# Attention on eight cores: score and exponent matmuls with full-height operands, five slots for two heads each

## The chip, the cores and the metric

One Trainium2 chip, eight cores, each on its own two of the sixteen batch elements. The metric is the device time of the slowest core in microseconds, from launch to end. Nothing is exchanged between the cores; they share the memory of the chip.

## The reference

Four residual stages over `x` of 16 x 256 x 512; the third is the one that the change touches. Cut to it:

```python
x = x + tanh(g_xattn[0]) * L0_xattn(ctx, ctx, layernorm(x), ssm_kernel, D, 8)
x = x + tanh(g_ffn[0])   * L0_ffn(layernorm(x), ...)          # shared and routed experts ("moe")
x = x + tanh(g_xattn[1]) * L1_xattn(layernorm(x), ctx, mask, mask, Wq, bq, Wk, bk, Wv, bv)
x = x + tanh(g_ffn[1])   * L1_ffn(layernorm(x), gate_up_proj, down_proj)

def L1_xattn(target, source, target_mask, source_mask, Wq, bq, Wk, bk, Wv, bv):
    q, k, v = W @ (target | source | source) + b      # 16 heads of 16 rows, 512 columns
    dot = einsum('bhdt,bhds->bhts', q, k) / sqrt(16)
    mask = target_mask[..., None] * source_mask[..., None, :]
    dot = mask * dot - (1 - mask) * 1e6
    amap = softmax(dot) * mask
    return einsum('bhts,bhds->bhdt', amap, v)
```

## The kernel before

Per core there are 2 x 16 heads. Two heads are a **unit** (16 units); four heads, two units, are a group (8 groups). A head's 512 x 512 scores are four matmuls of 128 x 512 (k = 0..3), so a unit has eight score matmuls, S (`att_psS`, L1392), alternately of its two heads. DVE takes the negated maximum of each row of each (L1426). When a unit's eight are done, PE turns the maxima (L1323, `att_psM`), ACT copies them to `mrow` (L1246), and a small DMA, `maxima_in`, puts them as one more row under the queries. Then the product is computed again the other way round with that row in it: eight exponent matmuls, B (`att_psB`, L1354), of which ACT takes the exponential (L1294). AV (`att_psO`, L1313) multiplies by the values: four heads at once, each in its own 32 columns of the array. S and B each rotate through three PSUM tiles: S number n waits for the maxima of n - 3, B for the exponential of its own n - 3.

The operands of S and B lie in `qk`. A head has 52 rows: high, low and high parts of 16 rows, three rows for mask and bias, and the maxima. The first head of a unit has partitions 0 to 51, the second 64 to 115, and both lie side by side in a slot of queries and keys (`rows_of`). There are eight slots. The heads are read with their 52 rows alone:

```python
pe.matmul(psS[n % 3][:], rows_of(j)[:, u % SLOTS, 0, k * P:(k + 1) * P], rows_of(j)[:, u % SLOTS, 1, :], ...)
```

The order on PE is written out: S(n), then B(n - 19). As 19 is odd, the B behind each S is of the other head. AV follows the B with i = 3 and i = 7 of each unit from the third on (once per four S and four B, here called a **half** of a unit), and the turn of the maxima stands ahead of the third S of a unit. Of each two units there are four halves, two of them with a turn.

SyncE (SP) issues every DMA, in one written order. `fill` brings a head pair's queries and keys from `att_lay` in memory, where the moe phase and the attention's own projections spill them. The keys of units 4 to 7 are fetched during the moe phase, those of 0 to 3 after its last sum, the queries of 1 to 7 after the queries of the first batch element are spilled; those of unit 0 come straight from the projection (`straight`). In the loop, the slot of a unit that is through is filled at steps i = 0 and i = 4 of the next unit's B matmuls, and weights of the last phase are loaded at the other steps (`load`).

Of the kernel before, what the change touches and what calls it, by code (L numbers as in the profile page):

```python
# [7 lines left out]
F32 = mybir.dt.float32  # L8
F32R = mybir.dt.float32r
# [3 lines left out]
P = 128  # L13
CORES = 8
B = 16
BC = B // CORES
C = 256
L = 512
KC = C // P
# [16 lines left out]
FC = 3  # L36
# [4 lines left out]
AH = 16  # L41
HD = 16
# [4 lines left out]
HI, MASK, MAX = 0, 3 * HD, 3 * HD + 3  # L47
QROWS = MAX + 1
# [510 lines left out]
def moe_phase(nc, sem, s, d, m, lay, rows2, mrows):  # L559
# [9 lines left out]
    with ExitStack() as ctx:  # L569
        sb = lambda n, sh, dt=F32: ctx.enter_context(nc.sbuf_tensor(f"moe_{n}", sh, dt))  # L570
# [80 lines left out]
        def gpsimd(pool):  # L651
# [13 lines left out]
            for j in range(FC, CHUNKS):  # L665
                u, c = divmod(j, FC)
                if c == 0:
# [304 lines left out]
def attention_phase(nc, sem, s, d, m, lay, rows2, out, moe):  # L972
# [6 lines left out]

    SLOTS = 8  # L980
    BEHIND = 19
# [8 lines left out]
    f = {}  # L990
    with ExitStack() as both:
# [11 lines left out]
        with ExitStack() as ctx:  # L1003
# [3 lines left out]
            va = sb("va", [P, BC, LB, AH, 2 * HD])  # L1007
            qk = sb("qk", [P, SLOTS, 2, L], F32R)
            bv = sb("bv", [P, C]); mcg = sb("mcg", [P, BC, LB])
# [25 lines left out]

        rows_of = lambda head: qk[head * P // 2:head * P // 2 + QROWS]

        T = ROWT
        EXPERT_SUMS = T * MU

        def fill(eng, u, sides=slice(0, 2), heads=range(2)):

            b, pair = divmod(u, AH // 2)
            j, within = divmod(pair, AH // 2 // KC)
            for o in range(sides.start, sides.stop):
                eng.wait_ge(s["lay_out"][b, o, j], 16 * 3)
            for head in heads:
                eng.dma_start(rows_of(head)[:, u % SLOTS, sides].bitcast(F32),
                              bass.AP(tensor=lay.tensor, offset=((b * 2 + sides.start) * QROWS * AH + 2 * pair + head) * L,
                                      ap=[[AH * L, QROWS], [QROWS * AH * L, sides.stop - sides.start], [1, L]])).then_inc(fill_in[u % SLOTS], 16)  # L1050

        queries, keys = slice(0, 1), slice(1, 2)

        def maxima_in(eng, u):

            eng.wait_ge(mcopy_ok, u + 1)
            eng.dma_start(qk[MAX:MAX + P // 2 + 1:P // 2, u % SLOTS, 0, :].bitcast(F32), mrow[:, u % 2, :].bitcast(F32)).then_inc(max_in[u % 2], 16)

        @block.sync
        def _(sp):  # L1060
# [3 lines left out]
            for b in range(BC):  # L1064
                for j in range(KC):
                    sp.wait_ge(s["lay_out"][b, 1, j], 16 * 3)
            for u in range(SLOTS // 2, SLOTS):
                fill(sp, u, keys)
# [5 lines left out]
            def straight(head, row, part):  # L1074
                sp.dma_start(rows_of(head)[row * HD:(row + 1) * HD, 0, 0, :].bitcast(F32), part[head:P:AH // KC, 0, :].bitcast(F32)).then_inc(fill_in[0], 16)

            rows(0)
            rows(1)
            sp.wait_ge(s["down_ok"], EXPERT_SUMS)
            for u in range(SLOTS // 2):  # L1080
                fill(sp, u, keys)
            for head in range(2):
                sp.dma_start(rows_of(head)[MASK:QROWS, 0, 0, :].bitcast(F32), lay[0, 0, MASK:QROWS, head, :]).then_inc(fill_in[0], 16)
            rows(2)
# [13 lines left out]
            for u in range(1, SLOTS):  # L1098
                fill(sp, u, queries)
            maxima_in(sp, 0)  # L1100
            for j in range(KC):
# [45 lines left out]
            for e in range(UNITS):  # L1147
                for i in (0, 2, 4, 6):
# [11 lines left out]
                    if i in (0, 4) and 0 < e < UNITS - SLOTS + 1:  # L1160
                        fill(sp, e - 1 + SLOTS, heads=(i // 4,))
                    elif e >= 2 and n < FE + 6 * LB:
                        if n == 0:
                            for j in range(KC):
                                sp.wait_ge(s["lay_out"][1, 0, j], 16 * 3)
                        load(n)
                        n += 1
            for g in range(UNITS // 2 - 4, BY_DMA):
                store(g)
            ffn["sync"](sp)  # L1170

        @block.gpsimd
# [127 lines left out]
        def _(pe):  # L1300
# [41 lines left out]
            def exponents(n):  # L1342
# [35 lines left out]
            for n in range(8 * UNITS + BEHIND):  # L1378
# [5 lines left out]
                if u < UNITS:  # L1384
                    k, j = divmod(i, 2)
                    if i == 0:
                        pe.wait_ge(fill_in[u % SLOTS], 16 * ((10 if u % SLOTS == 0 else 4) + 2 * (u // SLOTS)))
# [17 lines left out]
        def _(dve):  # L1405
            moe["vector"](dve)

            def invert(g):
# [382 lines left out]
```

## Time and profile before

| | us |
|---|---|
| median of two runs | 432.13 (430.73 to 433.54) |
| the profiled execution | 430.08 |
| span of its slowest core, 6 | 428.4 |
| spans of the other cores | 414.7 to 425.6 |
| PE busy, core 6 | 364.7 (85%) |
| DVE, ACT, POOL busy, core 6 | 277.3, 176.6, 165.3 |

The span runs from the first to the last instruction of a core. The 1.7 us between it and the time of the same execution lie outside it. Of core 6 the attention's S and B matmuls take the stretch from 247 us to 364 us, between the moe phase and the last one. The granted clock is given as a share of 2.4 GHz: 1.00 is that, 0.50 is 1.2 GHz. PE's busy time is modelled, and a matmul's record is longer than its share of a stream; the distance between starts tells the pace.

### The profile page before, as it was taken

To read this page: it belongs to the slowest core of one execution; us is meant where nothing else is said; L and a number is where in the kernel's file an instruction comes from. 1 tells how busy PE (TensorE), PEld (TensorE's weight loads), DVE (VectorE), ACT (ScalarE), POOL (GpSimd) and SP (SyncE) were. 2 spreads that over 40 slices of the span, in tenths; PEclk is the share of its full clock that TensorE was granted. 3 is DMA by queue.
4 is the path that set the end of the run, shared out by engine and by line. 5 is a ranking of instruction groups with operands and counts; after the bars stand their busy time and mean duration, and the time that the engine had idled before them with its cause. 6 is when DMAs were issued, how large, how long until landed. Compare 5 with 4: busy or idle time off the path is not lost.

```text
span 428.4 us, 5278 instructions; the slowest of 8 cores (414.7 to 428.4 us)
## 1 busy us (share of the span) xinstructions
PE 364.7 (85%) x1692; PEld 250.4 (58%) x1692; DVE 277.3 (65%) x462; ACT 176.6 (41%) x318; POOL 165.3 (39%) x152
## 2 busy tenths in 40 slices
PE   1496869577989999999999969998898798859796
PEld 1395758465878888888888824432333222347584
DVE  3576899986853627173444669768887752778572
ACT  2152311014432424240340426757876656626070
POOL 4457477621910313031220590001442285336631
PEclk9997698698999999999999975569999878969899
DMA  6899695230495384520131486345667730355031
GB/s 146 176 198 252 203 250 107 76 147 9 141 357 121 113 217 127 201 94 0 37 131 49 150 244 191 98 121 137 161 175 184 183 99 28 119 200 192 5 147 51
DMA packets 27925, 60.36 MB, mean 141 GB/s; under 512 B 5100, under 2 KB 5356, under 8 KB 27126
## 3 DMA queue, kind: packets, MB, share of 16 engines
q1 hardware_dynamic: 26026, 55.20, 45.2%
q10 hardware_dynamic: 1872, 4.82, 4.0%
q8 instruction: 14, 0.23, 0.2%
q14 instruction: 13, 0.11, 0.1%
HBM read 50.49 MB, written 9.08 MB: 139 GB/s over the span
## 4 chain that ended last, share of the span: by engine, by line
PE 57%; DVE 5%; DMA 4%; POOL 4%; SPq 2%; ACT 1%; issue 1%; ACTq 0%; POOLq 0%; DVEq 0%
PE att_psS L1392 8%; PE att_psO L1313 6%; PE moe_psD L768 3%; PE att_psB L1354 3%; PE moe_psD L767 3%; PE moe_psD L769 3%; PE moe_psG L767 3%; PE moe_psG L768 3%; PE moe_psU L769 3%; PE moe_psG L769 3%; PE moe_psU L767 3%; PE moe_psU L768 3%; DMA att_qk<-att_mrow 3%; DVE att_nmax L1426 2%; POOL cwb L661 2%; PE att_psS L1313 1%
## 5 line engine op out<-in xcount | busy, mean ns | idle before, releaser
L1426 DVE TENSOR_REDUCE att_nmax<-att_psS 128x1 f32<-128x512 f32 x128 | 79.6, 681 | 27.1 <-PE att_psS L1392 26.8
L1294 ACT ACTIVATE att_pt<-att_psB 128x512 f32<-128x512 f32 x128 | 68.9, 595 | 33.1 <-PE att_psB L1354 24.2
L390 PE MATMUL mix_psY<-mix_kv,mix_skew 128*128 128x288 f32 (+3 forms) x256 | 55.4, 383 | 15.2 <-DMA mix_skew<-taps_pad 10.7
L1392 PE MATMUL att_psS<-att_qk 52*128 52x512 f32 x128 | 57.5, 548 | 5.6 <-DMA att_qk<-att_lay 3.1
L390 PEld LDWEIGHTS mix_psY<-mix_kv,mix_skew 128*128 128x128 f32 x256 | 49.0, 229 | 21.8 <-issue 13.7
L1354 PE MATMUL att_psB<-att_qk 52*128 52x512 f32 x128 | 56.6, 540 | 4.2 <-DMA att_qk<-att_mrow 2.8
L1392 PEld LDWEIGHTS att_psS<-att_qk 52*128 52x128 f32 x128 | 25.9, 224 | 45.0 <-DVE att_nmax L1426 31.5
L670 POOL TENSOR_TENSOR moe_hid<-moe_hid,cwb 128x512 f32<-128x512 f32 x12 | 19.0, 1590 | 82.4 <-DVE moe_hid L895 61.3
L895 DVE TENSOR_TENSOR moe_hid<-moe_psU,moe_act_g 128x512 f32<-128x512 f32 x15 | 10.3, 690 | 49.9 <-issue 31.1
L1313 PE MATMUL att_psO<-att_pt,att_va 128*32 128x512 f32 x224 | 33.9, 684 | 0.8 <-ACT att_pt L1294 0.5
L1354 PEld LDWEIGHTS att_psB<-att_qk 52*128 52x128 f32 x128 | 24.6, 216 | 16.8 <-ACT att_pt L1294 10.8
L726 ACT ACTIVATE moe_act_g<-moe_psG 128x512 f32<-128x512 f32 x15 | 8.8, 597 | 59.3 <-PE moe_psG L769 59.3
L286 POOL TENSOR_TENSOR mix_zs<-mix_z 128x352 f32<-128x352 f32 x24 | 22.3, 932 | 26.3 <-DVE mix_z L491 26.3
L1202 POOL TENSOR_TENSOR att_yo<-att_osb,mbc 128x512 f32<-128x512 f32 x5 | 6.4, 1275 | 56.2 <-ACT att_osb L1255 34.1
L1513 POOL TENSOR_TENSOR ffn_dn_lo<-ffn_dn_raw,ffn_dn_hi 128x512 fp32r<-128x512 f32 x12 | 19.3, 1645 | 10.6 <-ACT ffn_dn_hi L1533 10.6
L486 DVE TENSOR_TENSOR mix_z<-mix_psY,mix_qq 128x256 f32<-128x256 f32 x32 | 13.3, 414 | 11.0 <-PE mix_psY L390 7.7
L362 ACT ACTIVATE mix_oc<-mix_o 128x256 f32<-128x256 f32 x8 | 3.3, 413 | 40.8 <-DVE mix_o L507 40.8
L503 DVE TENSOR_REDUCE mix_o<-mix_zs 128x88 f32<-128x352 f32 x24 | 17.8, 746 | 2.9 <-ACT mix_oc L362 2.9
L768 PE MATMUL moe_psD<-moe_dn_lo,moe_h_hi 128*128 128x512 f32 x48 | 19.2, 399 | 0.0
L767 PE MATMUL moe_psD<-moe_dn_hi,moe_h_hi 128*128 128x512 f32 x48 | 18.9, 394 | 0.0
L769 PE MATMUL moe_psD<-moe_dn_hi,moe_h_lo 128*128 128x512 f32 x48 | 18.8, 392 | 0.0
L1650 DVE TENSOR_TENSOR ffn_gu_lo<-ffn_gu_raw,ffn_gu_hi 128x1024 fp32r<-128x1024 f32 x12 | 17.5, 1488 | 0.4 <-ACT ffn_gu_hi L1520 0.3
(280 smaller groups left out, 823.9 us busy)
## 6 DMA issues: line engine op xcount, KB each, us to landing
mix_skew<-taps_pad SPq DMA_DIRECT2D x32, 256.0 KB, 6.1
gu_raw<-in_moe_gu SPq DMA_DIRECT2D x4, 1536.0 KB, 7.1
ffn_gu_raw<-in_ffn_gu SPq DMA_DIRECT2D x16, 256.0 KB, 4.5
ffn_gu_raw<-in_ffn_gu SPq DMA_DIRECT2D x8, 512.0 KB, 5.9
moe_dn_raw<-in_moe_dn SPq DMA_DIRECT2D x5, 768.0 KB, 4.5
att_qk<-att_lay SPq DMA_DIRECT2D x16, 208.0 KB
att_qk<-att_lay SPq DMA_DIRECT2D x30, 104.0 KB
cwb<-cw_rows SPq DMA_DIRECT2D x12, 256.0 KB
```

Of the source, the lines that this page charges most:

```text
L286: pool.tensor_tensor(zs[:, h % RING], z[:, h % RING, :, 0:4, :], z[:, h % RING, :, 4:8, :], ALU.add).then_inc(half_ok, 1)
L390: mm = pe.matmul(psY[h % 4][:, lag * PAIRS:LB * PAIRS], skew[:, h % SKEWS, lag * P:(lag + 1) * P], kv[:, g % 2, h % QUAD, 0:LB - lag, :].r ...
L670: pool.tensor_tensor(hid[:, j % 2, :], hid[:, j % 2, :], cwb[:, u % 2, c, :], ALU.mult).then_inc(hid2_ok, 1)
L767: pe.matmul(o, w_hi, x_hi, start=first, stop=False)
L768: pe.matmul(o, w_hi, x_lo, start=False, stop=False)
L769: return pe.matmul(o, w_lo, x_hi, start=False, stop=last)
L1294: act.activation(pt[:, e % PTS, k, j, :], psB[(8 * e + i) % 3][:], ACT.Exp).then_inc(exp_ok, 1)
L1313: mm = pe.matmul(psOut(g)[2 * HD * h:2 * HD * (h + 1), :], va[:, b, k, h0 + h, :], pt[:, (2 * g + h // 2) % PTS, k, h % 2, :], start=(k == ...
L1354: pe.matmul(psB[n % 3][:], rows_of(j)[:, e % SLOTS, 1, k * P:(k + 1) * P], rows_of(j)[:, e % SLOTS, 0, :], start=True, stop=True).then_inc ...
L1392: pe.matmul(psS[n % 3][:], rows_of(j)[:, u % SLOTS, 0, k * P:(k + 1) * P], rows_of(j)[:, u % SLOTS, 1, :], start=True, stop=True).then_inc ...
L1426: dve.tensor_reduce(nmax[:, u % 2, j, k:k + 1], psS[n % 3][:], AX.X, ALU.max, negate=True).then_inc(max_ok, 1)
L1513: pool.tensor_tensor(part("dn_lo", e)[:, k, :], raw("dn", e)[:, k, :], part("dn_hi", e)[:, k, :], ALU.subtract).then_inc(dnlo_ok, 1)
```

## The change

S and B get operands of all 128 partitions. `qk` is now five slots of [128, side, head, 512]: both heads lie in partitions 0 to 51, each in a tile of its own, and the partitions below are set to zero once. The eight slots took 32 KB of a partition, the five take 40. `room(u)` gives unit u its slot, shifted by two. Three slots are zeroed by POOL inside the moe phase, two by DVE at its end (`empty`, `early_rooms`); a fill waits for that. A fill is now one DMA for both heads of one side, keys at i = 0 and queries at i = 4, with rows of 4 KB in place of 2 KB. In the loop a slot comes free at the same step as before, and is filled with the unit that is five ahead of the one that is through, in place of eight. Keys of units 0 to 2 are fetched early, of 3 and 4 with the queries. The 8192 bytes of `dynamic_dma_scratch_size` leave the room for it.

```diff
-    SLOTS = 8
+    SLOTS = 5
+    FIRST = 2
-            qk = sb("qk", [P, SLOTS, 2, L], F32R)
+            qk = sb("qk", [P, SLOTS, 2, 2, L], F32R)
-        rows_of = lambda head: qk[head * P // 2:head * P // 2 + QROWS]
+        room = lambda u: qk[:, (u + FIRST) % SLOTS]
+        zeros_ok = [sem(f"zeros_ok{i}") for i in range(SLOTS)]
+        empty = lambda eng, u: eng.memset(room(u).bitcast(F32), 0.0).then_inc(zeros_ok[u % SLOTS], 1)
...
-        def fill(eng, u, sides=slice(0, 2), heads=range(2)):
+        def fill(eng, u, o):
...
-            for head in heads:
-                eng.dma_start(rows_of(head)[:, u % SLOTS, sides].bitcast(F32),
...
+            eng.wait_ge(zeros_ok[u % SLOTS], 1)
+            eng.wait_ge(s["lay_out"][b, o, j], 16 * 3)
+            eng.dma_start(room(u)[0:QROWS, o].rearrange("p j l -> p (j l)").bitcast(F32),
+                          bass.AP(tensor=lay.tensor, offset=((b * 2 + o) * QROWS * AH + 2 * pair) * L,
+                                  ap=[[AH * L, QROWS], [1, 2 * L]])).then_inc(fill_in[u % SLOTS], 16)
...
-            for u in range(SLOTS // 2, SLOTS):
+            for u in range(SLOTS - FIRST):
                 fill(sp, u, keys)
...
-            sp.wait_ge(s["down_ok"], EXPERT_SUMS)
-            for u in range(SLOTS // 2):
-                fill(sp, u, keys)
...
             for u in range(1, SLOTS):
                 fill(sp, u, queries)
+                if u >= SLOTS - FIRST:
+                    fill(sp, u, keys)
...
                     if i in (0, 4) and 0 < e < UNITS - SLOTS + 1:
-                        fill(sp, e - 1 + SLOTS, heads=(i // 4,))
+                        fill(sp, e - 1 + SLOTS, keys if i == 0 else queries)
...
-                pe.matmul(psB[n % 3][:], rows_of(j)[:, e % SLOTS, 1, k * P:(k + 1) * P], rows_of(j)[:, e % SLOTS, 0, :],
+                pe.matmul(psB[n % 3][:], room(e)[:, 1, j, k * P:(k + 1) * P], room(e)[:, 0, j, :],
...
-                    pe.matmul(psS[n % 3][:], rows_of(j)[:, u % SLOTS, 0, k * P:(k + 1) * P], rows_of(j)[:, u % SLOTS, 1, :],
+                    pe.matmul(psS[n % 3][:], room(u)[:, 0, j, k * P:(k + 1) * P], room(u)[:, 1, j, :],
...
             moe["vector"](dve)
+            dve.wait_ge(s["down_ok"], EXPERT_SUMS)
+            for u in range(SLOTS - FIRST, SLOTS):
+                empty(dve, u)
```

On PE the order of instructions is the same; only the height of S and B is another. It is SP's order that moves. At the start of the attention, from the fetch of the bias to the first maxima (the first of it before, the second now; `att_lay` is the spilled queries and keys, `gu_hi` and `gu_lo` hold the projected queries, `rows` is memory for x):

```order
L1062 DMA att_bv<-in_b_v 128x256
L1048 DMA att_qk<-att_lay 52x512 x8
L1072 DMA rows<-x 128x512 x2
L1048 DMA att_qk<-att_lay 52x512 x8
L1083 DMA att_qk<-att_lay 4x512 x2
L1072 DMA rows<-x 128x512 x2
...
L1097 DMA att_mcol<-in_mask_t 128x8
L1048 DMA att_qk<-att_lay 52x512 x14
L1057 DMA att_qk<-att_mrow 2x4x128
```

```order
L1066 DMA att_bv<-in_b_v 128x256
L1052 DMA att_qk<-att_lay 52x1024 x3
L1076 DMA rows<-x 128x512 x2
L1083 DMA att_qk<-att_lay 4x1024
L1076 DMA rows<-x 128x512 x2
...
L1097 DMA att_mcol<-in_mask_t 128x8
L1052 DMA att_qk<-att_lay 52x1024 x6
L1061 DMA att_qk<-att_mrow 1x8x128
```

Of the thirty fill issues there nine are left. Second, SP at the ninth and tenth unit of B, before and now, where the loop of fills used to end:

```order
L1057 DMA att_qk<-att_mrow 2x4x128
L1141 DMA ffn_gu_raw<-in_ffn_gu 128x512
L1130 DMA ffn_xa<-att_yo 4x4x512 x4
L1141 DMA ffn_gu_raw<-in_ffn_gu 128x512 x3
L1057 DMA att_qk<-att_mrow 2x4x128
```

```order
L1061 DMA att_qk<-att_mrow 1x8x128
L1052 DMA att_qk<-att_lay 52x1024
L1132 DMA ffn_xa<-att_yo 4x4x512 x4
L1143 DMA ffn_gu_raw<-in_ffn_gu 128x512
L1052 DMA att_qk<-att_lay 52x1024
L1143 DMA ffn_gu_raw<-in_ffn_gu 128x512
L1061 DMA att_qk<-att_mrow 1x8x128
```

Three more units have two fills each in the loop, and the weight loads that stood in their place move back by about a unit. On POOL and DVE the zeroing is new (POOL, in the moe phase):

```order
L672 TENSOR_TENSOR moe_hid<-moe_hid,cwb 128x512 x3
L1041 MEMSET att_qk 128x2048 x3
L672 TENSOR_TENSOR moe_hid<-moe_hid,cwb 128x512 x9
```

On DVE two such instructions stand between the last one of the moe phase and the first maximum.

## Rows read from the trace of the kernel before

**Rows 1.** The page, slices of the span: granted clock in tenths.
```profile
PEclk9997698698999999999999975569999878969899
```
**Rows 2.** Core 6, busy time of each engine in a stretch.
```profile
255.00:271.70 16.70, 16.70 (x51) 7.95 (x49) 16.15 (x28) 10.91 (x23) 1.42 (x3) 0.50 0.56 172
```
**Rows 3.** Core 6, the maxima (L1426) alone: length, DVE busy (count), clock.
```profile
271.70:285.70 14.00, 8.38 (x14) 0.50 0.39 106
285.70:337.00 51.30, 41.84 (x68) 1.00 0.63 160
337.00:347.20 10.20, 5.27 (x9) 0.67 0.72 185
```
**Rows 4.** Core 6, timeline of PE over two halves: start, length, instruction.
```profile
291.54 0.49 PE L1392 MATMUL att_psS<-att_qk 52*128 52x512 f32 x1
...
294.44 0.50 PE L1392 MATMUL att_psS<-att_qk 52*128 52x512 f32 x1
294.45 0.72 PE L1354 MATMUL att_psB<-att_qk 52*128 52x512 f32 x2
...
295.72 0.49 PE L1392 MATMUL att_psS<-att_qk 52*128 52x512 f32 x1 [0.31 <-DVE att_nmax L1426]
...
296.15 1.07 PE L1313 MATMUL att_psO<-att_pt,att_va 128*32 128x512 f32 x8
297.14 0.50 PE L1392 MATMUL att_psS<-att_qk 52*128 52x512 f32 x1
```
**Rows 5.** Core 0, PE in the moe phase: full-height stream with four turns in it.
```profile
112.52 0.40 PE L769 MATMUL moe_psU<-zhi,gu_lo 128*128 128x512 f32 x1
112.76 0.60 PE L780 MATMUL moe_psD<-ident,moe_cw 128*8 128x128 f32 x4
...
113.42 0.40 PE L768 MATMUL moe_psG<-zlo,gu_hi 128*128 128x512 f32 x1
```
**Rows 6.** Core 6, PE at the end of the attention: B, then turns of full height.
```profile
359.56 0.50 PE L1354 MATMUL att_psB<-att_qk 52*128 52x512 f32 x1
359.99 0.66 PE L1332 MATMUL att_psS<-ident,att_osb 128*128 128x128 f32 x4
```
**Rows 7.** Core 6, PE passes from full-height projections to the first S.
```profile
246.81 0.39 PE L118 MATMUL att_psM<-zhi,w_lo 128*128 128x512 f32 x1
247.13 0.73 PE L1392 MATMUL att_psS<-att_qk 52*128 52x512 f32 x3
```
**Rows 8.** Core 6, timeline of PE in the last phase, at the lower clock.
```profile
382.15 0.63 PE L1576 MATMUL ffn_psG<-ffn_gu_hi,ffn_zhi 128*128 128x512 f32 x1
382.58 0.63 PE L1577 MATMUL ffn_psG<-ffn_gu_lo,ffn_zhi 128*128 128x512 f32 x1
```
**Rows 9.** Core 6, busy time in two stretches of the last phase.
```profile
381.40:384.70 3.30, 3.30 (x9) 2.54 (x8) 3.13 (x6) 1.10 (x2) 0.55 (x1) 0.50 0.00 0
384.70:388.00 3.30, 3.30 (x18) 2.70 (x17) 1.43 (x4) 2.84 (x5) 0.00 (x0) 0.99 0.00 0
```
**Rows 10.** Core 6, timeline of ACT and its idle time before.
```profile
300.25 1.08 ACT L1294 ACTIVATE att_pt<-att_psB 128x512 f32<-128x512 f32 x2 [1.45 <-PE att_psO L1313]
```
**Rows 11.** Core 6, timeline of SP at the start of the attention.
```profile
250.32 6.17 SPq L1048 DMA_DIRECT2D att_qk<-att_lay  x14
```
**Rows 12.** Core 6, timeline of DVE there: the first maxima, idle time before.
```profile
247.67 4.87 DVE L1426 TENSOR_REDUCE att_nmax<-att_psS 128x1 f32<-128x512 f32 x8 [3.53 <-PE att_psS L1392]
255.19 1.29 DVE L1426 TENSOR_REDUCE att_nmax<-att_psS 128x1 f32<-128x512 f32 x2 [2.65 <-PE att_psS L1392]
```
**Rows 13.** Core 6, timeline of POOL: idle time in the moe phase, and a large memset.
```profile
158.73 1.60 POOL L670 TENSOR_TENSOR moe_hid<-moe_hid,cwb 128x512 f32<-128x512 f32 x1 [11.14 <-DVE moe_hid L895]
...
251.65 1.83 POOL L1191 MEMSET att_va<- 128x2048 f32 x1
```
**Rows 14.** Core 6, timeline of SP: the maxima's DMA of a late unit.
```profile
333.90 0.56 SPq L1057 DMA_DIRECT2D att_qk<-att_mrow  x1
```
**Rows 15.** Core 6, timeline of PE: the B that waits for it.
```profile
339.18 0.50 PE L1354 MATMUL att_psB<-att_qk 52*128 52x512 f32 x2 [1.79 <-DMA att_qk<-att_mrow]
```

More of the change, by code:

```diff
@@ L666, in gpsimd @@
                 u, c = divmod(j, FC)
+                if j == 2 * FC:
+                    m["early_rooms"](pool)
                 if c == 0:
@@ L1034, in attention_phase @@
         block = both.enter_context(nc.Block())
-        rows_of = lambda head: qk[head * P // 2:head * P // 2 + QROWS]
+        room = lambda u: qk[:, (u + FIRST) % SLOTS]
+        zeros_ok = [sem(f"zeros_ok{i}") for i in range(SLOTS)]
+        empty = lambda eng, u: eng.memset(room(u).bitcast(F32), 0.0).then_inc(zeros_ok[u % SLOTS], 1)
         T = ROWT
         EXPERT_SUMS = T * MU
-        def fill(eng, u, sides=slice(0, 2), heads=range(2)):
+        def fill(eng, u, o):
             b, pair = divmod(u, AH // 2)
             j, within = divmod(pair, AH // 2 // KC)
-            for o in range(sides.start, sides.stop):
-                eng.wait_ge(s["lay_out"][b, o, j], 16 * 3)
-            for head in heads:
-                eng.dma_start(rows_of(head)[:, u % SLOTS, sides].bitcast(F32),
-                              bass.AP(tensor=lay.tensor, offset=((b * 2 + sides.start) * QROWS * AH + 2 * pair + head) * L,
-                                      ap=[[AH * L, QROWS], [QROWS * AH * L, sides.stop - sides.start], [1, L]])).then_inc(fill_in[u % SLOTS], 16)
-        queries, keys = slice(0, 1), slice(1, 2)
+            eng.wait_ge(zeros_ok[u % SLOTS], 1)
[3 more added lines that the diff above has]
+                                  ap=[[AH * L, QROWS], [1, 2 * L]])).then_inc(fill_in[u % SLOTS], 16)
+        queries, keys = 0, 1
         def maxima_in(eng, u):
             eng.wait_ge(mcopy_ok, u + 1)
-            eng.dma_start(qk[MAX:MAX + P // 2 + 1:P // 2, u % SLOTS, 0, :].bitcast(F32), mrow[:, u % 2, :].bitcast(F32)).then_inc(max_in[u % 2], 16)
+            eng.dma_start(room(u)[MAX:MAX + 1, 0].bitcast(F32), mrow[:, u % 2, :].bitcast(F32)).then_inc(max_in[u % 2], 16)
         @block.sync
@@ L1074, in straight @@
             def straight(head, row, part):
-                sp.dma_start(rows_of(head)[row * HD:(row + 1) * HD, 0, 0, :].bitcast(F32), part[head:P:AH // KC, 0, :].bitcast(F32)).then_inc(fill_in[0], 16)
+                sp.dma_start(room(0)[row * HD:(row + 1) * HD, 0, head, :].bitcast(F32), part[head:P:AH // KC, 0, :].bitcast(F32)).then_inc(fill_in[0], 16)
             rows(0)
             rows(1)
-            sp.wait_ge(s["down_ok"], EXPERT_SUMS)
-            for u in range(SLOTS // 2):
-                fill(sp, u, keys)
-            for head in range(2):
-                sp.dma_start(rows_of(head)[MASK:QROWS, 0, 0, :].bitcast(F32), lay[0, 0, MASK:QROWS, head, :]).then_inc(fill_in[0], 16)
+            sp.dma_start(room(0)[MASK:QROWS, 0].bitcast(F32), lay[0, 0, MASK:QROWS, 0:2, :]).then_inc(fill_in[0], 16)
             rows(2)
@@ L1170, in _, with early_rooms @@
             ffn["sync"](sp)
+        def early_rooms(eng):
+            for b in range(BC):
+                for j in range(KC):
+                    eng.wait_ge(s["lay_out"][b, 1, j], 16 * 3)
+            for u in range(SLOTS - FIRST):
+                empty(eng, u)
+        m["early_rooms"] = early_rooms
         @block.gpsimd
@@ L1386, in _ @@
                     if i == 0:
-                        pe.wait_ge(fill_in[u % SLOTS], 16 * ((10 if u % SLOTS == 0 else 4) + 2 * (u // SLOTS)))
+                        pe.wait_ge(fill_in[u % SLOTS], 16 * ((8 if u % SLOTS == 0 else 2) + 2 * (u // SLOTS)))
                     if n < 2:
@@ L1784 @@
         maps.append({f"in_{k}": v for k, v in {**common, **{k: np.ascontiguousarray(v) for k, v in own.items()}}.items()})
-    nc = bacc.Bacc("TRN2", target_bir_lowering=False, num_devices=CORES)
+    nc = bacc.Bacc("TRN2", target_bir_lowering=False, num_devices=CORES, dynamic_dma_scratch_size=8192)
     d = {k[3:]: nc.dram_tensor(k, v.shape, mybir.dt.from_np(v.dtype), kind="ExternalInput").ap() for k, v in maps[0].items()}
```

## The prediction

> **What bounds the kernel now.** I read the granted clock over the span first, because a change of operand height can act on it. It is low in four slices from the 24th on, at 5 and 6 tenths [rows 1]: the first part of the attention, where 0.50 is 1.2 GHz. Next the busy time by stretch. From 255 to 271.7 us PE is busy for all of the 16.70 us, with half-height S and B, and the clock stays at 0.50 [rows 2]; it is back only from 285.7 [rows 3], after AV, which is of full height, has joined. What that costs is read from the count of maxima, eight to a unit. DVE begins one each 0.60 us when it is the bound: (4.87 - 0.68) / 7 from eight in a row; at 255 to 271.7 it does 27 in 16.7 us, so there it is the bound and the low clock costs next to nothing. With AV it makes 14 in 14.0 us at the low clock and 68 in 51.3 us at the high one, 1.00 against 0.754 each; the 9 in 10.2 us after 337 hold a wait and a second spell of low clock [rows 3]. So at the high clock a unit takes 8 x 0.754 = 6.03 us, and neither DVE (4.8) nor PE's own work fills it.
>
> What fills it is the loop in the timeline of PE. S and B start together at 294.44 and 294.45: two half-height matmuls, one in the upper and one in the lower half of the array, go at once. Three pairs go so, the fourth waits for DVE, AV starts 1.71 us after the first S, and the next S 0.99 us after AV: a half of 2.70 us [rows 4].
>
> **The pace at the high clock.** This is the term with most in it. At full height S and B can't go together. A stream of full-height matmuls starts one each 0.23 to 0.24 us (112.52 to 112.76) [rows 5]. Four S and four B are 8 x 0.23 = 1.84 us where the pairs took 1.71. That is only 0.13 more, for two reasons. The pairs waited for DVE at the fourth; serially the fourth S is due at 6 x 0.23 = 1.38, just after the 1.28 at which it started now (295.72). And the last matmul of a pair holds PE for 0.43 us before AV can start (295.72 to 296.15), not 0.23. The same 0.43 stands between a half-height B and a turn of full height and width (359.56 to 359.99) [rows 6], so it is the price of leaving the half-height mode, whatever follows: 0.20. Entering it costs 0.09: 0.32 us from a full matmul to the first S, against 0.23 [rows 7]. Both vanish. AV to S then is 0.90. Half: 1.84 + 0.90 = 2.74 against 2.70. In the two of four halves with a turn of the maxima, PE waits for DVE ahead of it today and takes 2.90 (291.54 to 294.44) [rows 4]; now 8 x 0.23 + 0.11 + 0.90 = 2.85 (four such turns take 0.43 us between the others [rows 5]). One half in four is held by ACT, whose exponentials wait until AV has freed their tile (1.45 us idle) [rows 10]. It is what is left of two units: 12.06 - 2.70 - 2 x 2.90 = 3.56; AV ends 0.09 earlier, so 3.47. Two units: 2.74 + 2 x 2.85 + 3.47 = 11.91 against 12.06. Less 0.07 a unit, for the 11 units that have S, B and AV: **-0.8 us**.
>
> What the trace of before doesn't show is a full-width, full-height matmul before or behind AV, which uses 32 columns. The nearest rows are the four turns of 8 columns amid full-width ones: 112.52, then 112.76 (0.24, a plain step), and from their start to the second matmul behind them 0.66, which is four turns of 0.107 and one step of 0.23 [rows 5]. So narrow columns cost no switch; I take none. The upper bound is the row-height price, 0.29 us in each of three halves of four, 0.44 a unit: +4.8 us in 11 units. The lower one is nothing.
>
> The Trainium skill, TensorEngine Tiling (Array Packing), Key Properties, says that a change of tiling mode, not just of tile, drains TensorE. For the rows of the array the trace agrees (0.20 and 0.09); for columns [rows 5] doesn't show it. By the rule the sum would take the upper bound, and it is a rival below.
>
> That the pairs run at once is seen in their starts [rows 4]. The Trainium skill, TensorE: Matmul & The Clock Gate, Why this matters for your kernels, wants operands of few rows put in different row groups for this very reason, so it speaks against the change; with nothing set against it, four more matmuls a half at 0.23 would be 0.92 in each of 22 halves, +20 us. The rows with the wait for DVE and the price of leaving the mode bring that to nothing.
>
> **The clock.** Full-height matmuls have raised it within reach: in the last phase PE runs them at a pace of 0.43 us at 1.2 GHz [rows 8], 3.3 us of that at 0.50, and the next 3.3 us are at 0.99 [rows 9]. The half-height ones did not in 16.7 us. Zeros in the lower rows make the operands full-height, and I take it that they act as such. Then the high clock is back by about 260 us. In 271.7 to 285.7 the 14 maxima then take 14 x 0.754 = 10.6 us: **-3.4 us**. In 255 to 271.7 only 27 x 0.02 = **-0.5 us** is to be had, as DVE is the bound. From 337 to 347.2, nine at 0.754 are 6.8, the wait for the maxima row is 1.8, and 1.6 is left to the clock; I count half: **-0.8 us**.
>
> **The DMAs.** After the queries are spilled SP issues 14 fills in 6.17 us, 0.44 each; now six. Unit 1 needs the first two, now one: **-0.4 us** of the wait behind the first eight maxima, where DVE stands idle for 2.65 us [rows 11, 12]. Eleven fills and the wait for the last moe sum before the projections go too, where SP waits for the projections anyway: nothing. SP's first row of maxima goes out some 3.5 us sooner, but the first B is late enough already.
>
> **The zeroing.** A room is 2048 columns. POOL takes 1.83 us for such a memset; three are 5.5 us and fall between two of its products where it is idle for 11.14 us [rows 13]. Nothing, and DVE, which needs POOL's next product, never sees it. On DVE two of them stand before the first maximum, behind 3.53 us of idle time [rows 12]. Bounds: half of POOL's time each or, by 512 columns in 0.60 us, 2.4 each, 4.8 together, which delays the first maxima by up to 1.3. Behind unit 0 there is the idle 2.65 us to take it up. Nothing.
>
> **Sum.** -0.8 - 3.4 - 0.5 - 0.8 - 0.4 = -5.9 us: span 428.4 to 422.5. With the 1.7 us outside it 424.2, against 430.08 of the profiled execution, which lies 0.5% under the median of the two runs; on the median's scale 424.2 x 432.13 / 430.08 = **426.2 us**. The other cores end at 425.6 or sooner and have the same terms, so core 6 stays the last or is replaced by one not later.
>
> **Rivals.**
> *More than that.* If the wait for the maxima row (1.8 us at 339) goes too, the other half of the low spell there (0.8) and half of the idle 2.65 behind unit 0 (1.3), the span is 418.6, the time 422.3. For it: fewer DMAs, with rows twice as long. Against: that wait is DMA latency, 333.90 to 339.18 is 5.3 us for 4 KB [rows 14, 15]. 0.17.
> *The drain for columns*, as above: +4.8, 431.0 us. Against it [rows 5]. 0.13.
> *Fills come late.* With five slots the queries are fetched nine steps before their first S: 9 x 0.754 = 6.8 us, where eight slots gave 33 steps. The 5.3 us of a tiny DMA in the busy stretch [rows 14, 15] and some 1.3 us for 208 KB at the 160 GB/s there [rows 3] are 6.6: just enough. At 1 us more for each of five fills, +5: 431. S stands ahead of B in PE's order, so a late fill would stop both. 0.12.
> *The clock stays low*, because zeros count for nothing. Then each S and B is 0.43 us, one behind the other: 0.86 a step where DVE needs 0.60. From the first B to the first AV 19 steps lose 0.26 each, 4.9 us; with AV a unit takes 16 x 0.43 and two AV of 2 x 0.90, 10.5 us in place of 8.0. The spell lasts two such units, +5.0, and, as its work takes longer, one more, +4.5 over the high clock. With +14.4 in place of -4.7 the time is 445 us, slower. It decides when B begins: if the clock is up by then nothing of it is left. Against it the low spells that ended after 3.3 us of full-height work [rows 9]; for it only that no row shows zeros. 0.10.
>
> **Chances.** My forecast 0.48, at 426.2 (421 to 429), and the four rivals as given. Range: leaving out the slow case and little else, 419 to 433. Faster by over 2% (below 423.5; two per cent is about what a measurement can tell here from no change): the first rival and a quarter of the forecast, 0.30. Slower (above 440.8): 0.10. Within: 0.60.
>
> **What would show it.** Clock: 1.00 from about 260 us, in place of 285.7. Pace: S and B start 0.23 apart, never together; 0.23 from B to AV, 0.90 from AV to S; 0.75 us per maximum in the stretch with AV. If B to AV is still 0.43, the column rival holds. Fills: waits of S for `att_lay` beyond the first. POOL's products of the moe phase at the same times. What would make me wrong: a pace set by something that the pairs hid, such as the longer weight loads of full height, or a core other than 6 that is held by its DMAs.

## The result and the profile after

The changed kernel takes 437.67 us in the median of 11 runs (435.18 to 442.2), the kernel before, over the same runs, 430.94: a ratio of 1.0195 (95%: 1.0149 to 1.0241). It is slower, by 1.5 to 2.4%; 426.2 was forecast, and the range ended at 433. In some executions of every kernel the cores of one die are granted a lower clock and take some per cent longer; the medians in this document are over all executions, the ratios over those without this. Its profiled execution took 437.25 us, with spans of 425.5 to 435.5 us; the slowest core is 4. The lines of the code have moved: S is now L1404, B L1366, AV L1325, the turn of the maxima L1335, the maxima L1441, a fill L1052, the copy of the reciprocals L1125.

Where the time went is read stage by stage. The starts of the maxima cut the attention into units on every core; the means over the eight cores, in us, of one profiled execution each (two kernels of the experiments stand beside them):

| stretch | before | changed | e12: changed, copy spread | e11: before, copy spread |
|---|---|---|---|---|
| start to first maximum | 243.7 | 244.8 | 243.9 | 243.7 |
| unit 0 | 7.0 | 6.8 | 6.9 | 6.7 |
| units 1 to 3 | 14.9 | 14.6 | 14.7 | 14.9 |
| units 4 to 6 | 20.9 | 18.6 | 18.6 | 21.0 |
| units 7 and 8 | 12.1 | 12.9 | 12.9 | 12.0 |
| units 9 to 14 | 40.5 | 48.7 | 41.4 | 36.3 |
| unit 15, to the last exponential | 22.2 | 22.4 | 21.7 | 22.1 |
| to the end | 60.0 | 61.1 | 60.2 | 60.0 |
| whole span, mean | 421.4 | 429.9 | 420.3 | 416.8 |

The gain is there, in units 1 to 6 (-2.6). Units 7 and 8, without a stall, have lost 0.8; units 9 to 14 have lost 8.1 (40.54 and 48.67 before rounding). Two stretches at the ends have lost some 1 us each.

**The clock.** The page's granted clock, in tenths:

```profile
PEclk9997969598999999999999959999999998979899
```

In place of the four low slices of [rows 1] from the 24th on there is one. By windows of core 4, the maxima alone (length, DVE busy and count, clock):

```profile
252.00:263.00 11.00, 8.02 (x14) 0.53 0.86 209
263.00:275.00 12.00, 12.00 (x22) 1.00 0.28 91
275.00:308.00 33.00, 25.49 (x42) 1.00 0.57 145
308.00:340.00 32.00, 19.19 (x31) 0.95 0.54 141
```

The clock is full from 263 us on. In [rows 3] the stretch with AV began at half of it. But at the full clock 42 maxima take 33.0 us here, 0.786 each, against 0.754 in [rows 3], and in the last window 31 take 32.0.

**The pace.** Core 4, timeline of PE over three halves, to be laid beside [rows 4]:

```profile
278.71 0.50 PE L1404 MATMUL att_psS<-att_qk 128*128 128x512 f32 x1
279.05 0.39 PE L1366 MATMUL att_psB<-att_qk 128*128 128x512 f32 x1
279.28 0.40 PE L1404 MATMUL att_psS<-att_qk 128*128 128x512 f32 x1
...
280.43 0.40 PE L1366 MATMUL att_psB<-att_qk 128*128 128x512 f32 x1
280.76 1.06 PE L1325 MATMUL att_psO<-att_pt,att_va 128*32 128x512 f32 x8
281.75 0.50 PE L1404 MATMUL att_psS<-att_qk 128*128 128x512 f32 x1
...
283.24 0.27 PE L1335 MATMUL att_psM<-ident,att_nmax 128*8 128x128 f32 x1
283.27 0.48 PE L1404 MATMUL att_psS<-att_qk 128*128 128x512 f32 x1
283.59 0.40 PE L1366 MATMUL att_psB<-att_qk 128*128 128x512 f32 x1
283.92 1.06 PE L1325 MATMUL att_psO<-att_pt,att_va 128*32 128x512 f32 x8
284.91 0.50 PE L1404 MATMUL att_psS<-att_qk 128*128 128x512 f32 x1
...
287.26 0.50 PE L1366 MATMUL att_psB<-att_qk 128*128 128x512 f32 x1 [0.28 <-ACT att_pt L1306]
287.83 1.06 PE L1325 MATMUL att_psO<-att_pt,att_va 128*32 128x512 f32 x8
288.83 0.50 PE L1404 MATMUL att_psS<-att_qk 128*128 128x512 f32 x1
```

Of the seven steps between S and B in the first half six are 0.22 to 0.24, as forecast. The other one, the first behind AV, is 0.34 (278.71 to 279.05); the last B to AV is 0.33 (280.43 to 280.76) and AV to S 0.99, where 0.23 and 0.90 were forecast. The half is 3.04 us, not 2.74: 0.10 too much at each of three places. The half with a turn is 3.16 (281.75 to 284.91), and the one held by ACT 3.92 (284.91 to 288.83). So the turn with its 8 columns adds 0.12, about the 0.11 that was forecast for its own work, and nothing like AV's 0.30.

**The fills.** Core 4, waits of PE from 240 to 380 us:

```profile
PE att_psS L1404 <- DMA att_qk<-att_lay: 9.7, 4, 4.1
PE att_psB L1366 <- DMA att_qk<-att_mrow: 2.1, 1, 2.1
```

In the kernel before, core 6, 240 to 380 us:

```profile
PE att_psS L1392 <- DMA att_qk<-att_lay: 3.1, 1, 3.1
PE att_psB L1354 <- DMA att_qk<-att_mrow: 2.8, 2, 1.8
```

In the mean of the cores the waits for fills rose from 2.4 to 9.0 us, those for the maxima's row fell from 3.5 to 1.0. Of the fills' waits the first, at unit 1, is the old one: this S starts 3.0 us behind the one ahead of it in the kernel before, 2.9 now. The three new ones are, on all eight cores, at units 10, 12 and 14: there S starts 3.0, 2.0 and 2.1 us later than by a plain step, in the mean. No odd unit waits. SP's timeline on core 4 tells why the even ones do:

```profile
300.36 0.43 SPq L1119 DMA_DIRECT2D att_rec_rows<-att_rden  x1
300.88 0.36 SPq L1052 DMA_DIRECT2D att_qk<-att_lay  x1
301.34 0.62 SPq L1112 DMA_DIRECT2D att_den<-att_osb  x1
302.01 0.48 SPq L1146 DMA_DIRECT2D ffn_dn_raw<-in_ffn_dn  x1
302.59 0.56 SPq L1125 DMA_DIRECT2D att_rec<-att_rec_rows  x1
303.24 0.46 SPq L1052 DMA_DIRECT2D att_qk<-att_lay  x1
```

Once in two units SP waits for the reciprocals, issues their copy to 128 partitions (`att_rec`, 256 KB) and only then the queries of unit 10. The updates of its semaphore tell on how many DMA engines that copy runs. It has five: one 0.4 us behind the end of its issue (303.57), too early for any data, and four from 310.56 to 311.68 us. So it runs on 4 engines and takes 9.1 us. A fill has fourteen, one early and thirteen behind it: 13 engines. Of the thirteen of unit 10's queries nine come by 308.36, and the last four at 311.46, 311.84, 312.17 and 312.71, behind those of the copy. It is so each time: at units 10, 12 and 14 of all eight cores, 24 fills, the last mark of the fill comes 0.4 to 1.0 us behind the last one of the copy, and S starts with it. The chain of waits has the fill behind it:

```profile
303.24 9.46 DMA att_qk<-att_lay
312.71 0.04 issue
312.75 0.50 PE att_psS L1404
```

The fill of unit 9 had landed 4.7 us after its issue. And a stall can cost more than its length. Core 4 behind this one (length, then busy time and count of PE, its weight loads, DVE, ACT and POOL, then clock and DMA):

```profile
313.80:317.20 3.40, 3.40 (x13) 1.09 (x12) 1.54 (x4) 0.49 (x2) 2.61 (x2) 0.50 0.37 100
317.20:330.00 12.80, 11.42 (x58) 5.78 (x57) 9.02 (x16) 8.96 (x19) 0.00 (x0) 1.00 0.44 119
```

PE has been idle for 4.11 us until 312.75, the clock is down to 0.50 from 313.8 on for 3.4 us, and AV takes 1.86 us in it (314.97 to 316.83) in place of 0.99.

### The profile page after: what moved, and what is told of

The parts are those of the page before. It is cut to its first block, busy times and chain, and to the rows that moved or that the text cites. A ratio compares the mean times of both kernels' runs of the same rounds, so it can differ in the third digit from the quotient of the medians.

```text
span 435.5 us, 5281 instructions; the slowest of 8 cores (425.5 to 435.5 us)
## 1 busy us (share of the span) xinstructions
PE 368.4 (85%) x1692; PEld 261.6 (60%) x1692; DVE 280.0 (64%) x464; ACT 176.9 (41%) x318; POOL 170.1 (39%) x155
## 4 chain that ended last, share of the span: by engine, by line
PE 56%; DMA 9%; POOL 4%; DVE 3%; SPq 2%; ACT 1%; issue 1%; ACTq 0%; POOLq 0%; DVEq 0%
PE att_psS L1404 7%; DMA att_qk<-att_lay 6%; PE att_psB L1366 6%; PE att_psO L1325 4%; PE moe_psD L770 3%; PE moe_psD L769 3%; PE moe_psD L771 3%; PE moe_psG L769 3%; PE moe_psG L770 3%; PE moe_psU L771 3%; PE moe_psU L769 3%; PE moe_psG L771 3%; PE moe_psU L770 3%; DMA att_qk<-att_mrow 2%; POOL cwb L661 1%; PE att_psS L1325 1%
## 5 line engine op out<-in xcount | busy, mean ns | idle before, releaser
L1441 DVE TENSOR_REDUCE att_nmax<-att_psS 128x1 f32<-128x512 f32 x128 | 79.3, 679 | 27.8 <-PE att_psS L1404 27.8
L1404 PE MATMUL att_psS<-att_qk 128*128 128x512 f32 x128 | 58.9, 477 | 11.2 <-DMA att_qk<-att_lay 9.7
L1366 PE MATMUL att_psB<-att_qk 128*128 128x512 f32 x128 | 52.3, 419 | 2.6 <-DMA att_qk<-att_mrow 2.1
L1404 PEld LDWEIGHTS att_psS<-att_qk 128*128 128x128 f32 x128 | 25.3, 199 | 46.3 <-DVE att_nmax L1441 28.1
L1366 PEld LDWEIGHTS att_psB<-att_qk 128*128 128x128 f32 x128 | 24.2, 192 | 15.9 <-ACT att_pt L1306 10.2
L1325 PE MATMUL att_psO<-att_pt,att_va 128*32 128x512 f32 x224 | 30.5, 620 | 0.8 <-ACT att_pt L1306 0.5
```

The costliest lines, as they stand in the source:

```text
L1325: mm = pe.matmul(psOut(g)[2 * HD * h:2 * HD * (h + 1), :], va[:, b, k, h0 + h, :], pt[:, (2 * g + h // 2) % PTS, k, h % 2, :], start=(k == ...
L1366: pe.matmul(psB[n % 3][:], room(e)[:, 1, j, k * P:(k + 1) * P], room(e)[:, 0, j, :], start=True, stop=True).then_inc(b_ok, 1)
L1404: pe.matmul(psS[n % 3][:], room(u)[:, 0, j, k * P:(k + 1) * P], room(u)[:, 1, j, :], start=True, stop=True).then_inc(s_ok, 1)
L1441: dve.tensor_reduce(nmax[:, u % 2, j, k:k + 1], psS[n % 3][:], AX.X, ALU.max, negate=True).then_inc(max_ok, 1)
```

## The experiments

The expectations name the theories. Times are medians; each ratio is against the kernel before on the same chip. The first four ran together.

**e1: the fills first.**

```diff
+                    if i in (0, 4) and 0 < e < UNITS - SLOTS + 1:
+                        fill(sp, e - 1 + SLOTS, keys if i == 0 else queries)
                     if i == 0 and e % 2 == 0 and 3 <= e // 2 < BY_DMA + 3:
                         factors(e // 2 - 3)
...
-                    if i in (0, 4) and 0 < e < UNITS - SLOTS + 1:
-                        fill(sp, e - 1 + SLOTS, keys if i == 0 else queries)
-                    elif e >= 2 and n < FE + 6 * LB:
+                    if not (i in (0, 4) and 0 < e < UNITS - SLOTS + 1) and e >= 2 and n < FE + 6 * LB:
```

> The changed kernel with one thing moved: at the steps i = 0 and i = 4 SP issues the fill of keys or queries ahead of the reciprocals' DMAs (factors, repeated), not behind them. In the changed kernel S waits for att_lay at the first matmul of units 10, 12 and 14, 7.1 us in the mean of the cores beyond the plain step, and these are the units whose queries are issued right behind the copy of the reciprocals to 128 partitions (att_rec). Theory A, the fills are late because that copy is ahead of them on the same DMA engines: the three waits fall below 1 us together, and the time to 431 (437.7 - 6.7). Theory B, nine steps are too few for any fill when the weights are loaded beside them: the waits stay above 4 us, the time above 435.

431.09 us, ratio 1.0024 (0.9981 to 1.0066). The waits at units 10, 12 and 14 fell from 7.1 us to 0.3, 0.2 and nothing, 0.5 together; 1.2 us are new at unit 13 and 0.3 at unit 15. Units 9 to 14 fell from 48.7 to 41.5. Theory A holds. Nine steps are enough for a fill that is not behind the copy, but for the 1.2 us at unit 13, whose cause was not looked for.

**e2: five slots, half height.** `SLOTS = 5` in the kernel before (in the last five of its eight slots, since the lower memory is in use during the moe phase; so the keys of unit 0 alone are fetched late).

> The kernel before, half-height operands, with five slots in use in place of eight, nothing else. Theory A (a short lead, with the copy of the reciprocals ahead): S waits for att_lay at units 10, 12 and 14 as in the changed kernel, 4 to 7 us together, the clock and the pace stay as before, the time is 435 to 438. Theory C, the waits come from full height, by its DMAs with rows of 4 KB and both heads at once: no such waits here, the time stays at 431.

437.35 us, ratio 1.0161 (1.0107 to 1.0215). Core 2, waits of PE:

```profile
PE att_psS L1392 <- DMA att_qk<-att_lay: 10.2, 4, 4.3
```

In the mean 9.4 us, the starts before units 10, 12 and 14 late by 4.7, 1.8 and 2.1. So the late fills come with the slots: with the height and the DMAs of before they are all there, and theory C is out. The clock is 0.50 behind the stalls here too, and PE's clock on the page has more low slices than before:

```profile
PEclk9998988688999999999999955799696598979999
```

**e3: 52 rows of the full-height tiles.**

```diff
-                pe.matmul(psB[n % 3][:], room(e)[:, 1, j, k * P:(k + 1) * P], room(e)[:, 0, j, :],
+                pe.matmul(psB[n % 3][:], room(e)[0:QROWS, 1, j, k * P:(k + 1) * P], room(e)[0:QROWS, 0, j, :],
```

and the same for S.

> The changed kernel with S and B reading only the 52 rows that hold data; layout, zeroing, slots and DMAs are those of the changed kernel, and both heads now use the same row group. Theory A, the rows of zeros count for the clock: the low spell lasts from about 250 to 285 us again, S and B run one after another at 0.43 us there, and the time is 443 to 450. Theory B, the shorter low spell has another cause (fewer DMAs, the order of the fills): the clock is up by 262 us as in the changed kernel, and the time is 436 to 440.

507.15 us, ratio 1.1652 (1.1563 to 1.1741), far beyond either theory: the low clock of theory A, but not for 35 us alone. The clock does not come back with AV; it is at 0.50 for 174 to 201 us, through all or nearly all of the attention. Core 5, two windows of 23.4 us, two units each:

```profile
290.00:313.40 23.40, 23.40 (x67) 10.50 (x66) 10.97 (x17) 10.55 (x22) 1.27 (x1) 0.50 0.26 82
313.40:336.80 23.40, 23.40 (x67) 10.41 (x66) 11.13 (x18) 9.88 (x20) 6.78 (x5) 0.50 0.33 94
```

PE is busy throughout and the clock stays down. That S and B read the 76 rows of zeros is the only difference of the changed kernel from this one, so matmuls of full height do bring the clock back here though their lower rows are zeros, and 52 rows, one matmul at a time, do not, even with AV between them.

**e4: AV for two k at once**, on top of e1.

```diff
-                if i in (3, 7) and 2 <= e < UNITS - 2:
-                    outputs(e // 2 - 1, 2 * (e % 2) + i // 4)
+                if i == 3 and 2 <= e < UNITS - 2:
+                    for k in (0, 1):
+                        outputs(e // 2 - 1, 2 * (e % 2) + k)
```

> As e1_fill_first, and AV for two k at once, behind the B with i = 3, in place of one behind i = 3 and one behind i = 7: as much work in half as many blocks. Theory A, going to the 32-column tiles of AV and back costs 0.30 us each time (B to AV 0.33 in place of 0.23, S to the next B behind AV 0.33, AV to S 0.99 in place of 0.90): a unit loses 0.30, and the wait of the exponentials for AV goes too (0.77 in each two units), so the time is 3 to 7 us under that of e1_fill_first. Theory B, the longer half comes from the weight loads of full height or from AV's own work: a block of two takes twice a block of one, and the time is within 1 us of e1_fill_first.

430.45 us, ratio 1.0027 (0.9983 to 1.0072): in time the same as e1, as theory B had it; theory A's 3 to 7 us didn't come. But the block itself is theory A's. Core 1, timeline of PE at a block:

```profile
288.34 0.46 PE L1366 MATMUL att_psB<-att_qk 128*128 128x512 f32 x1
288.72 1.92 PE L1325 MATMUL att_psO<-att_pt,att_va 128*32 128x512 f32 x16
290.58 0.50 PE L1405 MATMUL att_psS<-att_qk 128*128 128x512 f32 x1
290.91 0.40 PE L1366 MATMUL att_psB<-att_qk 128*128 128x512 f32 x1
291.15 0.39 PE L1405 MATMUL att_psS<-att_qk 128*128 128x512 f32 x1
```

From the last B ahead of the block to the first B behind it are 2.57 us (288.34 to 290.91); with one k they are 0.33 + 0.99 + 0.34 = 1.66. So a k more takes 0.91, and of the 0.75 that a block takes beside its work two plain steps are 0.46: 0.29 is paid once a block, however long it is. That is the price of going over to AV and back. The weight loads of full height are no cause of it: the plain steps have them too, and they take 0.19 us at either height. But of 0.30 a unit only 0.2 arrives (units 7 and 8: 12.5 in place of 12.9): DVE becomes the bound, since it stands idle during the longer block and has three PSUM tiles to live on.

```profile
284.87 4.88 DVE L1442 TENSOR_REDUCE att_nmax<-att_psS 128x1 f32<-128x512 f32 x8 [1.49 <-PE att_psS L1405]
```

Eight maxima in a row and the idle time ahead of them are the 6.37 us of this unit; its others take 6.2 to 6.4. And the waits for the maxima's row are 4.2 us (e1: 2.6), which takes up more of the gain.

The next four ran together too. **e9: the copy of the reciprocals as four DMAs**, on the changed kernel.

```diff
-                sp.dma_start(rec[:], bass.AP(tensor=rec_rows.tensor, offset=0, ap=[[L, GH], [0, 2 * HD], [1, L]])).then_inc(rec_in, 16)
+                for h in range(GH):
+                    sp.dma_start(rec[2 * HD * h:2 * HD * (h + 1), :], bass.AP(tensor=rec_rows.tensor, offset=h * L, ap=[[0, 2 * HD], [1, L]])).then_inc(rec_in, 16)
```

> The changed kernel with one thing changed: the copy of the reciprocals to 128 partitions (att_rec, 256 KB) goes as four DMAs, one for each head, with the 32 repeats outermost; the fills stay behind it. In the changed kernel this DMA completes on few engines (5 completions, where a fill has 14) and takes 5.0 to 9.1 us. Theory A, the fills of units 10, 12 and 14 are late because a few DMA engines are held by that copy: the copies land in under 5 us, the three waits of S fall from 7.1 us to under 2.5, and the time to 432 to 434. Theory B, it is the place in SP's order (the fill waits until the reciprocals have landed, some 1.5 us after their issue) and the bytes ahead: the waits stay above 5 us and the time at 436 or more, as SP issues three more DMAs ahead of the fill.

428.52 us, ratio 1.0006 (0.9973 to 1.0039), better than expected by theory A. The same bytes now land 2.0 to 4.8 us after their issue, 2.9 in the median, in place of 5.0 to 9.1, and a copy of 64 KB completes on 16 engines. The three waits are 1.8 us together, with the fills still behind the copy. It is not the place in SP's order alone, then, but the few engines: four of the fill's thirteen shares stood behind 256 KB on 4 engines. (The 5 completions of the expectation are these four and the early mark, the 14 thirteen and one.)

```profile
att_rec<-att_rec_rows SPq DMA_DIRECT2D x8, 64.0 KB, 2.9
```

**e5: both, fills first and the copy spread.**

> e1_fill_first with the copy of the reciprocals as four DMAs. What is left there of DMA waits in the attention is 4.5 us for att_lay (3.6 of it at unit 1, before the loop) and 2.6 us for the maxima rows, in the mean of the cores. Theory A, the maxima rows too are held by the copy on few engines: their waits fall below 1 us and the time is 427 to 429. Theory B, they wait for the bytes of the weights: no change, 430 to 432.

426.34 us, ratio 0.9932 (0.9902 to 0.9962): theory A. The waits for the maxima's row are 2.9 us on one core and none on the other seven, 0.4 in the mean against 2.6; for fills 3.9 us are left, 3.0 of them at unit 1.

**e7: these two and AV for two k.**

> e4_av_by_two with the copy of the reciprocals as four DMAs: full height, fills first, AV for two k at once, and the copy spread. e4_av_by_two has 4.2 us of waits for the maxima rows in the mean of the cores. Theory A: they fall below 1 us, the time is 424 to 427, below the kernel before (429 to 431) by 1%. Theory B: no change, 430.

424.43 us, ratio 0.9898 (0.9866 to 0.9931): theory A, with 0.4 us of waits for the maxima's row left in the mean of the cores, against 4.2 in e4.

**e8: the kernel before with AV for two k and the spread copy.**

> The kernel before (half height, eight slots) with AV for two k at once and the copy of the reciprocals as four DMAs, the same two edits without full height. It has 3.5 us of waits for the maxima rows, and leaving and entering the half-height mode for AV costs 0.29 us a block, 11 blocks fewer, and the 1.45 us wait of the exponentials in each two units. If full height is worth its clock (a low spell of 10 us in place of 34), this kernel stays 2 to 4 us above e7_all, at 426 to 429. If the pairs of S and B are worth more than the clock, it is below e7_all, at 420 to 424.

428.04 us, ratio 0.9975 (0.9939 to 1.0011). The number is in the first window of the expectation; its reason is not the one given there. Units 7 and 8 took 13.8 us against 12.1: at half height the longer block makes the clock fall again once in two units (core 2, 300 to 330 us, clock 0.89 with no wait above 0.4):

```profile
300.00:330.00 30.00, 27.50 (x152) 9.02 (x152) 21.88 (x38) 19.62 (x42) 12.09 (x9) 0.89 0.63 166
```

So this kernel was no fair partner for e7. It said nothing on full height by itself, which the last runs were made for.

**e10: the kernel before with the spread copy alone.**

> The kernel before with the copy of the reciprocals as four DMAs and nothing else. It has 3.5 us of waits of B for the maxima rows in the mean of the cores. Theory A, full height by itself costs nothing at the high clock once that copy is out of the way: e9_rec4_only (428.5, the changed kernel with the same edit) is level with this kernel or below it, and this one is at 427 to 430. Theory B, full height by itself is a loss (0.4 us a unit of pace against 3 us of clock): this kernel is at 424 to 426.5, some 3 us below e9_rec4_only.

425.94 us, ratio 0.9809 (0.9748 to 0.987): theory B by its time, and by the ratio, 8 us below the kernel before, lower still. So it ran again beside its full-height counterpart and e7, on one chip.

> e10_before_rec4 again, to stand on one chip beside its full-height counterpart: the kernel before with the copy of the reciprocals as four DMAs. Stage by stage the traces give full height -2.7 us from unit 1 to the start of unit 7 (clock), +0.5 to +0.8 in units 7 and 8 (pace), and, with the copy spread on both sides, +4.0 in units 9 to 14 (41.2 against 37.2): theory B, full height by itself is a loss of 2 to 3 us. Then this kernel is at 424.5 to 427, and 2 to 3 us below e12_full_rec4. Theory A, it is level with it within 1 us.

> e9_rec4_only again, on the same chip: the changed kernel with the copy of the reciprocals as four DMAs. Theory B: 428 to 430, 2 to 3 us above e11_half_rec4. Theory A: level with it.

> e7_all again, on the same chip: full height, fills first, the copy as four DMAs, AV for two k at once. At 424 to 425. It removes the late fills and half of the switches to AV's tiles, so by theory B it makes up what full height costs and stands 0 to 2 us below e11_half_rec4; if the two are level, full height as a whole has brought nothing that the spread copy does not bring without it.

| | us | ratio to before (430.87 here) |
|---|---|---|
| e11, half height, copy spread | 423.22 | 0.9822 (0.978 to 0.9863) |
| e12, full height, copy spread | 427.79 | 0.9939 (0.9907 to 0.9972) |
| e13, full height, fills first, copy spread, AV by two | 425.51 | 0.9856 (0.9814 to 0.9898) |

e11 is lower than its expectation by 1.3 us, the other two near theirs. Full height as a whole, with its five slots, costs 0.9939 / 0.9822, 1.2%, with the copy out of the way on both sides. e13 makes most of it good and isn't below e11; their intervals overlap. By the medians the fastest version found is thus the kernel before with one DMA in four pieces. Windows of two units of one core each, the maxima alone, e11 (core 0) and then e12 (core 7):

```profile
289.20:301.20 12.00, 9.94 (x18) 1.00 0.55 158
```
```profile
287.00:299.90 12.90, 10.00 (x17) 1.00 0.51 139
```

Sixteen maxima from the start of one to the start of another (the counts take in what the ends cut), no stall, full clock on both: 12.0 us against 12.9.

## Why the prediction was wrong, step by step

**The pace: this step failed, in size and sign.** The sentence is "So narrow columns cost no switch; I take none." Each plain half was to take 2.74 and takes 3.04. A unit was to be 0.07 us shorter and is 0.42 longer: units 7 and 8 take 5.61 + 6.42 = 12.03 us in e11 and 6.20 + 6.67 = 12.87 in e12. Over 11 units that is +4.6 us where -0.8 stood. The bound that I had worked out, 0.29 a half, was right to 0.01, for a mechanism to which I gave 0.13. What misled was the nearest row: four turns of 8 columns amid a full-width stream [rows 5] took their own time and no more, and so does the turn in the changed kernel (0.12). But a turn is one matmul at a time, and AV's four heads run at once, each in its own 32 columns: in the changed kernel they start at 280.76, 280.76, 280.77 and 280.78. Narrow is not the same as tiled. e4 shows the price paid once a block; that it is the four tiles that ask for it, and nothing else about AV, is argued from these rows, as no run has AV in one tile.

The Trainium skill, TensorEngine Tiling (Array Packing), Key Properties, says that a change of tiling mode drains TensorE. The trace of the changed kernel agrees: 0.10 us ahead of AV, 0.09 from AV to S and 0.10 behind the first S, at 2.4 GHz. It had been weighed against a row that showed another thing.

The second half of that step held: the steps are 0.23, B to AV is shorter than the 0.43 of before, and the pairs are not worth 20 us. The waits of the turn for the maxima, 3.3 us in the mean of the cores before, are gone.

**The clock: right.** Units 1 to 6 gain 2.6 us, net of the slower pace that units 5 and 6 have already, which I estimate at the 0.8 of units 7 and 8; that is 3.4 against the 3.9 forecast for this part (3.4 and 0.5). The low spell ends between 250 and 263 us on the eight cores, on each before its first AV (265 to 275 us); in the kernel before it ended 3 to 12 us behind the first AV on every core. e3 bears out the reason, more strongly than I had thought: without the rows of zeros the clock stays low until the last B of the attention or close to it. The 0.8 us of the later low spell can't be read from the changed kernel, whose stalls make low spells of their own; with the copy spread, the low clock from unit 9 to the last exponential is 0.0 us at full height (e12) and 2.6 at half height (e11), in the mean.

**The DMAs: no gain, where 0.4 us was forecast.** The step to the first S of unit 1 was 3.0 us before and is 2.9 now. SP's six issues take 3.2 us in place of 6.2, but the one fill that unit 1 waits for is twice as large and lands 5.3 us after its issue on core 4, where the two of before took 3.0 and 3.2 on core 6.

**The zeroing: right on POOL, short on DVE.** POOL's three take 5.30 us where it waits for DVE, and it still waits 6.79 behind them. DVE's two end too late for the first maximum: it starts 1.29 us behind the first S, 0.53 before, in the mean of the cores, and PE waits for it, 1.11 us on core 4. The idle time behind unit 0 was to take this up and did so in small part: the first maximum of unit 1 comes 8.1 us behind the first S, 7.5 before. That is 0.6 us where the sum had nothing, and the seven kernels of the experiments with full height all have it (8.0 to 8.9 us, against 7.2 to 7.5 in the four others of half height).

```profile
147.44 5.30 POOL L1041 MEMSET att_qk<- 128x2048 f32 x3
159.54 1.60 POOL L672 TENSOR_TENSOR moe_hid<-moe_hid,cwb 128x512 f32<-128x512 f32 x1 [6.79 <-DVE moe_hid L897]
...
247.46 1.76 DVE L1041 MEMSET att_qk<- 128x2048 f32 x1 [0.38 <-issue]
```
```profile
249.83 3.08 PE L1404 MATMUL att_psS<-att_qk 128*128 128x512 f32 x5 [1.11 <-DVE att_nmax L1441]
```

**The fills: a rival at 0.12, and it came.** The price was near: "+5" against 7.1 us of waits at three units, of which 2.5 replace waits for the maxima's row, and some more for the clock behind each stall. The mechanism was another. I compared the lead, 6.8 us, with a tiny DMA's 5.3 plus 1.3 for the bytes; a fill that has no such copy ahead needs 3.0 to 4.7 us in the loop up to unit 9 (cores 1 and 4). What I didn't look at is what stands ahead of the fill in SP's order, once in two units, and that this DMA runs on few engines. The order of the instructions showed the first, and the completions of its semaphore in the trace of before the second; it took 5.0 to 6.2 us there on core 6. With eight slots nobody felt it but the maxima's row: with the copy spread its waits fall from 3.5 us to 0.4 (e11), so the 5.3 us that I took for the plain latency of a tiny DMA were in good part a wait for this copy. Issued at 295.00 us on the same core, the same DMA landed in 1.6.

Added up for units 9 to 14: +2.5 of pace, +7.1 of fills and -2.5 of the maxima's row are 7.1 of the 8.1 us; the other 1.0 is not assigned. Low clock behind the stalls is in it, but the kernel before has low spells there too. **Two rivals came together**, each priced at some +5 and each given a chance of its own, as if one excluded the other. 426.2 + 4.8 + 5 is 436.0; the measured time is 437.67. The missing 1.7 us are about the size of the 0.6 us of the zeroing and the 1.1 us of the last stretch.

Not settled: the last stretch is 1.1 us longer in the changed kernel, while e12 and e11 are within 0.2 there. The trace tells the place: PE's wait for `ffn_xa`, which holds the attention's outputs, is 4.6 us in the mean of the cores, 3.4 before. That these outputs come later is a likely cause; no run was made for it.

## What to carry to other kernels

When a buffer loses slots, list for each fill what stands ahead of it in the queue at its latest step, and on how many engines that DMA runs; a lead that is longer than a normal landing is still too short behind a copy that holds a few engines. Judge a switch between matmul shapes by a row that has the same tiles, not the same width. And rivals that don't exclude each other belong in the range as a sum.

## What the runs showed of the hardware

- A DMA whose source has four outermost rows, repeated 32 times inside, runs on 4 engines and needs 5.0 to 9.1 us for 256 KB in the busy stretch (core 4); as four DMAs with the 32 repeats outermost, 2.0 to 4.8 us each, on 16 engines. A fill issued behind it on the same queue landed 0.4 to 1.0 us behind it, in 24 of 24 cases, for its four shares on those engines. In the kernel before that is worth 1.8% (e11).
- The Trainium skill, DMA: Bandwidth & Descriptors, Why a DMA increments its semaphore by 16 and not by 1, says that of a DMA of SP only the engines that it uses, 16 at most, post a completion, and that the issuing sequencer writes the rest of the 16 at once. The traces agree: one mark within 0.5 us of the issue's end and then 4 for the copy of the reciprocals, one and then 13 for a fill, and 16 marks for a copy of 64 KB.
- Full-height operands with 76 rows of zeros bring the clock back to 2.4 GHz 7 to 14 us after its fall; the same data read as 52 rows, one matmul at a time, keep it at 1.2 GHz for 174 to 201 us, AV included, with PE busy for all of the 46.8 us looked at (e3).
- Of PE's time 0.29 to 0.30 us goes with each change from full-width S and B to AV's four tiles and back, once a block, at 2.4 GHz (e4).
- Behind a wait of 4.1 us (core 4, unit 10) the clock was at 1.2 GHz for 3.4 us.
